# Exp columns written by a one-element maximum on VectorE, and distinct source indices in the empty rows of the sorted edge tables of a graph kernel

## The diff under test

GpSimd clears the tile that fills the tables, and then writes into the first word of each of its records an integer, 18 times the partition plus the column, in place of zero; SyncE's two fills wait for that too. So an empty row names a source node that differs from partition to partition and from column to column; its other words stay zero. In the summing stage VectorE's copy of the exp columns becomes a reduction by maximum along an added axis of one element, which gives the same values.

```diff
+PAD_STEP = 18
...
-            sp.wait_ge(s_fill, 1)
+            sp.wait_ge(s_fill, 2)
             sp.dma_start(rows_pair.rearrange("(p c) k -> p (c k)", p=P), zeros[:, :]).then_inc(s_fill, 16)
             sp.dma_start(rows_dst.rearrange("(p c) k -> p (c k)", p=P), zeros[:, 0:NCD * REC]).then_inc(s_fill, 16)
...
             pool.memset(zeros[:, :], 0.0).then_inc(s_fill, 1)
-
-            pool.wait_ge(s_fill, 1 + 32)
+            pool.wait_ge(s_fill, 1)
+            pool.iota(zeros[:, :].bitcast(I32).rearrange("p (c k) -> p c k", k=REC)[:, :, 0], [[1, NS]], base=0,
+                      channel_multiplier=PAD_STEP).then_inc(s_fill, 1)
+
+            pool.wait_ge(s_fill, 2 + 32)
...
-                v.tensor_copy(val[:, q, :, D:HX], s_sb[:, bass.ds(4 * g, 4), :]).then_inc(s_vx, 1)
+                v.tensor_reduce(val[:, q, :, D:HX], s_sb[:, bass.ds(4 * g, 4), :].unsqueeze(3), X,
+                                ALU.max).then_inc(s_vx, 1)
```

More of the change, by code:

```diff
@@ L73 @@
 ROWS_STORED = 2 * (NG - 1)
+assert (P - 1) * PAD_STEP + NS <= N
 assert EC % PIECE == 0 and PIECE % 4 == 0 and 0 < LAST < EC and EC % U == 0 and SEGS * SEGC == EC and SEGS % 2 == 0 and SEGC % MID == 0
```

## What the kernel has to compute

```python
h = (x @ W.T).reshape(n, H, D)                     # H = 8 heads of D = 32
h_src, h_dst = h[src], h[dst]
alpha = einsum('ehd,hd->eh', h_src, a_src) + einsum('ehd,hd->eh', h_dst, a_dst)
enc = relu(edge_attr @ edge_W.T + edge_b).reshape(-1, H, D)
alpha = leaky(alpha + sum(enc * h_dst, axis=-1), 0.2)
ex = exp(alpha - segment_max(alpha, dst)[dst])
denom = segment_sum(ex, dst)
attn = ex / maximum(denom[dst], 1e-10)
out = segment_sum(h_src * attn[..., None], dst).reshape(n, H * D) + bias
x = layernorm(x + out)
```

## Baseline

| | |
|---|---|
| median time of 3 runs | 3030.04 us (3027.95 to 3031.69) |
| time of the profiled execution | 3030.28 us |
| its span | 3028.5 us |
| busy: PE / DVE / ACT / POOL | 81% / 59% / 35% / 61% |
| gathers of h rows, issue of the first to issue of the last | 2130.3 to 2659.2 us |
| copies of exp columns, first to last start | 2709.2 to 2975.5 us |
| the 104 copies (line 1836) | 169 / 684 / 1917 ns (min / median / max), 97.2 us in all |

### One profiled run, no edit

The page is one execution under the profiler, slowest core; times in us unless marked ns, Lnnn a source line. Parts: engine busy times, 40 slices in busy tenths (PEclk is TensorE's granted clock), DMA queues, the critical chain, the costliest instruction groups (busy, mean ns, idle before and its releaser), DMA issues.

```text
span 3028.5 us, 46970 instructions
## 1 busy us (share of the span) xinstructions
PE 2444.8 (81%) x9398; PEld 1573.7 (52%) x9399; DVE 1797.2 (59%) x4277; ACT 1068.3 (35%) x3018; POOL 1846.8 (61%) x1738
## 2 busy tenths in 40 slices
PE   6999976477777779999899999999776667727772
PEld 5888843255555544445444454445555555525552
DVE  7765559899999940001344401113777777768888
ACT  1222221488888830000000000000333333347773
POOL 4777777777777760000067777760677777747774
PEclk9999979699989999999999999998888888869997
DMA  3000010355555564443344444442577777757772
GB/s 128 3 4 3 3 25 3 112 183 183 183 183 183 183 208 132 135 129 112 101 124 122 122 123 132 133 138 86 176 217 217 216 218 219 212 122 215 207 210 82
DMA packets 425651, 415.44 MB, mean 137 GB/s; under 512 B 85386, under 2 KB 411489, under 8 KB 424929
## 3 DMA queue, kind: packets, MB, share of 16 engines
q1 hardware_dynamic: 367681, 348.28, 37.0%
q0 software_dynamic: 57888, 66.23, 9.8%
HBM read 247.08 MB, written 167.17 MB: 137 GB/s over the span
## 4 chain that ended last, share of the span: by engine, by line
PE 50%; POOL 14%; issue 11%; SPq 8%; DVE 6%; DMA 4%; DVEq 3%; ACT 2%; ACTq 0%; POOLq 0%
PE psum L912 27%; POOL gath L636 9%; SPq L489 6%; PE psum L724 5%; POOL rows_by_pair L597 5%; PE psum L1028 4%; DVEq L405 3%; PE psum L709 3%; PE psum L904 2%; DMA gath<-gat_rows,rec 2%; PE psum L783 1%; PE psum L842 1%; SPq L483 1%; PE psum L700 1%; ACT lw L1099 1%
## 5 line engine op out<-in xcount | busy, mean ns | idle before, releaser
L622 POOL DMA_INDIRECT rows_by_dst<-rec,place x392 | 381.1, 972 | 533.4 <-DVE place L1457 405.8
L912 PE MATMUL psum<-a_t,acc 128*128 128x512 f32 (+1 forms) x1400 | 553.7, 551 | 0.0
L636 POOL DMA_INDIRECT gath<-gat_rows,rec x416 | 403.3, 969 | 215.4 <-issue 116.2
L607 POOL DMA_INDIRECT rows_by_low_digit<-rec,place x392 | 438.0, 1117 | 127.6 <-issue 127.6
L842 PE MATMUL psum<-rhot,lw 128*128 128x256 f32 x1440 | 381.2, 419 | 160.1 <-ACT lw L1099 126.5
L597 POOL DMA_INDIRECT rows_by_pair<-rec,place x392 | 386.5, 986 | 161.5 <-issue 126.6
L842 PEld LDWEIGHTS psum<-rhot,lw 128*128 128x128 f32 x1440 | 276.5, 206 | 264.9 <-ACT lw L1099 163.7
L912 PEld LDWEIGHTS psum<-a_t,acc 128*128 128x128 f32 x1400 | 257.7, 195 | 271.7 <-issue 267.9
L1565 DVE SCALAR_TENSOR_TENSOR merged<-merged,same_of,psum 128x256 f32<-128x256 f32 x720 | 310.0, 477 | 30.5 <-PE psum L842 18.7
L912 PE MATMUL psum<-a_t,x 128*128 128x512 f32 (+1 forms) x700 | 294.3, 549 | 0.0
L1099 ACT ACTIVATE lw<-lhot,recs_pair 128x128 f32<-128x128 bf16 x720 | 236.8, 387 | 94.8 <-DVE lhot L1548 83.0
(11 more groups left out here) (319 smaller groups left out, 3464.7 us busy)
## 6 DMA issues: line engine op xcount, KB each, us to landing
a_t<-adjacency SPq DMA_DIRECT2D x450, 256.0 KB, 2.7
adjacency<-merged SPq DMA_DIRECT2D x721, 128.0 KB
gat_h_by_edge<-gath SPq DMA_DIRECT2D x104, 528.0 KB, 4.1
gath<-gat_h_by_edge SPq DMA_DIRECT2D x104, 528.0 KB, 4.0
gath<-gat_rows,rec POOLq DMA_INDIRECT x416
rows_by_pair<-rec,place POOLq DMA_INDIRECT x392
rows_by_low_digit<-rec,place POOLq DMA_INDIRECT x392
rows_by_dst<-rec,place POOLq DMA_INDIRECT x392
```

Of the source, the lines that this page charges most:

```text
L607: pool.indirect_dma_start(out=rows_low, in_=rec[:, c, :], out_offset=bass.IndirectOffsetOnAxis(ap=place[:, 1, c:c + 1], axis=0), in_offset ...
L622: pool.indirect_dma_start(out=rows_dst, in_=rec[:, c, :], out_offset=bass.IndirectOffsetOnAxis(ap=place[:, 0, c:c + 1], axis=0), in_offset ...
L636: pool.indirect_dma_start(out=gath[:, g % 4, c % 4, :], out_offset=None, in_=hh_dram, in_offset=bass.IndirectOffsetOnAxis(ap=rec_i[:, c, 0 ...
L912: i = pe.matmul(sums[b], table_g[:, w, b * P:(b + 1) * P], a_t[:, q % NA, 0:width(g)], start=False, stop=w == USED - 1)
```

## Forecast, written ahead of the run

The prediction took the late landing of the last gathers to bound the gather stage and VectorE's window-number load to pace the summing loop. Terms -7.2, -2 and +0.3 gave -9 us: 3021.0 us, range 3010.0 to 3027.0.

## Measured

Run time stayed within half a per cent, down by 0.28%.

The changed kernel takes 3022.01 us (median; 3020.37 to 3024.00), the kernel before, run beside it, 3030.63 us: a ratio of 0.9972, 95% interval 0.9963 to 0.9982, so 8.6 us less (5.5 to 11.2 by the interval). The profiled execution has a span of 3020.4 us against 3028.5.

The account below looks back on a forecast made before the run.

Parts of the forecast that it names:

- main term: Gather stage's end: with distinct sources the last landing falls from 10.6 to about 3.3 us, worth -7.2 us.
- the smaller one: Summing stage: shorter exp-column writes save 0.1 us in every second pair of groups, about -2 us over 52 pairs.
- The rival of the stores: Gather stage's end: kept-row stores sharing the queues cause the late landing, leaving only 2 us: 3028 us; no change 0.20.
- The iota: Kernel's start: the added instruction costs under a microsecond where the fills have time to spare, +0.3 us.

## Afterwards

### Why the prediction was right in its main term, and wrong in where the smaller one lay

**The main cause of the 8.6 us** is the late landing of the last gathers, which distinct sources took away. The table of edges by target has 13 columns at its end that no edge fills (the edges of each window of 128 targets, rounded up to whole columns, need 403 of the 416), and before the change all their records named row 0. The last gather then landed 10.65 us after its issue; with distinct sources it lands after 3.17 us, and VectorE, which waits for it, goes on 6.2 us earlier. Distinct sources alone, with VectorE's copy kept, brought 6.7 us (3023.29 against 3030.00 us, ratio 0.9977, 0.9968 to 0.9986). With row 1000 in every empty row, and all else as in the change, the time was that of the kernel before (ratio 1.0002, 0.9992 to 1.0011) and the last gather landed after 11.74 us. The prediction said that the landing would fall from 10.6 to about 3.3 us and VectorE go on 7.2 us earlier. That step held in its mechanism, and its size came out at 6.2 us; 1.3 us of the difference is that the last gather was issued later in the profiled execution (2660.54 against 2659.22 us). That time lies between 2658.1 and 2661.2 us in the kernels profiled here, also where nothing ahead of it differs: it was 2660.45 with the empty rows of the kernel before and the maximum alone. The later issue is therefore not laid to the change.

**What of the sharing is slow.** The prediction laid the late landing to empty columns whose 128 records all fetch row 0, and did not tell repeats within a column from a row that all columns share. The repeats are the smaller part. With one source per column, so 128 repeats within a gather but another row in the next, the last gather landed after 5.06 us: 1.9 us more than with distinct sources. (The rows of neighbouring columns lie side by side there, so closeness in place of equality is not excluded.) The rest, 5.6 us, needs columns in flight that share their row. The groups of 512 fetches then land 6.78 to 6.95 us apart (kernel before, the last three), while their issue takes 5.03: at about 1.87 us a group three of them gather 5.6 us of delay. That is 6.95 us / 512 = 13.6 ns for each fetch of 1,088 bytes; why one row is served no faster stays open.

**The rival of the stores.** The prediction's strongest way to no change was that the late landing came from the stores of kept rows, which it took to share the queues of the gathers. It is refuted: the stores are in every kernel, and the landing followed the sources alone, 3.2 us with distinct ones and 11.7 with row 1000. By its amounts the profile also has the gathers, which GpSimd issues, and the stores, which SyncE issues, in two queues (66 and 348 MB in the whole kernel).

**The exp columns: right that hardly any of them lies on the chain, wrong in where the gain is.** The copy waited for GpSimd's multiply and took up to 1.92 us; the maximum takes 0.18. The Trainium skill, SBUF — State Buffer, section Who interferes with whom, says that VectorE's copy can take the ports that it shares with GpSimd, that whichever comes second waits for the whole instruction of the first, and that a tensor_reduce does not take them on this chip. The traces agree: in the kernel before, a copy that started 0.20 us after a GpSimd multiply ended 0.04 us after it (2854.86 against 2854.82 us; the first row holds two multiplies of about 1.91 us), and the 104 reductions take 175 to 188 ns whatever GpSimd does.

```profile
2852.91 3.78 POOL L652 TENSOR_TENSOR ht<-gath,digits 128x1024 f32<-128x1024 f32 x2 [1.52 <-PE psum L1028]
2853.11 1.75 DVE L1836 COPY ht<-digits 128x32 f32 x1
```

The prediction expected 0.1 us less in every second pair of groups, where a copy ends together with the load of window numbers, and made it about 2 us over 52 pairs (26 times 0.1 would be 2.6). That step fails. From the sixth group's first add to the start of the last add the kernels with copies took 252.7 us (2730.55 to 2983.2 before; 2724.14 to 2976.8 with distinct sources alone), those with the maximum 252.8 to 252.9 (2722.20 to 2975.0 after). The loop gained nothing. What was gained lies in the opening, from the first exp column to the sixth group's first add: 21.3 and 20.3 us with copies, 19.2 to 19.7 with the maximum. There one copy stands between two groups with no register load beside it. VectorE's timeline of the kernel before, and then of the kernel after:

```profile
2719.58 0.42 DVE L1830 TENSOR_TENSOR x<-x,psum 128x264 f32 x1
2719.92 1.65 DVE L1836 COPY ht<-digits 128x32 f32<-128x32 f32 x1
2721.49 0.42 DVE L1830 TENSOR_TENSOR acc<-acc,psum 128x264 f32 x1
```

```profile
2712.86 0.42 DVE L1835 TENSOR_TENSOR x<-x,psum 128x264 f32 x1
2713.20 0.18 DVE L1841 TENSOR_REDUCE ht<-digits 128x32 f32<-128x32 f32 x1
2713.30 0.42 DVE L1835 TENSOR_TENSOR acc<-acc,psum 128x264 f32 x1
```

From the add before it to the add behind it the copy needs 1.91 us and the maximum 0.44, which is 1.47 us, once; in the kernel with distinct sources and the copy it is 1.38 against 0.44. A second such copy, two groups on, adds 0.16 us. The remaining 0.45 us of the 2.1 between these two openings goes with TensorE, which had run no matmul for 3.6 us before the stage's first: six to nine microseconds into the stage its granted clock was 0.50 (1.2 GHz) in the kernel before and 1.00 (2.4 GHz) in the kernel after, and the first group's four adds took 2.63 us from the first start to the last against 2.18. That clock differed also between kernels with the same VectorE code (with the maximum alone it was 0.50), so this part is not laid to the change. By the times the maximum is worth 1.1 us alone, which is not clear of noise (ratio 0.9993, 0.9984 to 1.0002), and 1.3 on top of the distinct sources. That the sum of -9 us came so close to -8.6 is in part luck: the main step was put somewhat too high, and the 2 us of the smaller one stood in the wrong place, with 1.1 to 1.3 us found in another.

**Why 77 us of VectorE's work are worth so little.** The prediction said that the load of window numbers, 1.84 us for a pair of groups, lies beside the copy and decides. So it was: in the loop the write of the exp columns fell from 1.66 to 0.19 us, and the next add still started 2.2 us after the write's start. That the load sets the loop is shown: with the loads left out, so that the sums go to fixed windows, the kernel took 2964.21 us and TensorE ran without a gap at 4.07 us a pair, where it was 5.19. That the load is what hides the copies is only half of it: without loads the kernel with copies was no slower than the one with the maximum (2961.80 against 2964.21 us, one execution each, and the same 214 us in the summing stage). There TensorE's pace left VectorE just the time. In neither loop does the chain wait for a copy to end.

**The iota**, which writes the distinct sources at the start, was put at under a microsecond and 0.3 us of time. It took 1.63 us and cost nothing that the trace shows: the first scatter, which needs the fills, is issued at 42.43 us after and at 42.46 before, as it waits for VectorE's places in both.

### What to carry to other kernels

Padding that is gathered should not name one row: a tail of padded columns that all fetch the same row can land later than the work ahead of it, and spreading the indices costs one iota. To see it, compare the time from issue to landing at the end of a stage with that in its middle, and look for a high DMA share at low GB/s. And before a long busy time on an engine is taken for a cost, look at what its sequencer does beside it: here a register load set the loop, and 77 us less of VectorE's busy time were worth about 1 us.

### What the runs showed of the hardware that was not expected

- A gather whose 128 fetches name one DRAM row landed 1.9 us later (5.06 against 3.17 us). If the neighbouring gathers fetch the same row too, the last two groups of 512 fetches land 6.8 to 7.6 us apart instead of 4.9 to 5.3, with the DMA share at 0.97 to 1.04 and 131 to 155 GB/s between 2660 and 2670 us, for row 1000 as for row 0.
- A load of eight window numbers into VectorE's registers takes 1.84 us, and the adds behind it wait. Leaving these loads out, with the adds on fixed windows, took 58 us off a kernel of 3022 us (one execution), more than six times what the change brought.
